# GpSimd converts the sigmoids of a quantised feed-forward layer, VectorE rounds three gate tiles

### What is the reference?

```python
def act_qdq(x):
    qmax = 2.0 ** (ACT_BITS - 1) - 1.0
    scale = jnp.maximum(jnp.max(jnp.abs(x)) / qmax, 1e-12)
    return jnp.clip(jnp.round(x / scale), -qmax - 1.0, qmax) * scale

def fixed_qdq_u16(x):
    scale = 1.0 / 65536.0
    return jnp.clip(jnp.round(x / scale), 0.0, 65535.0) * scale
...
x = act_qdq(x)
up = act_qdq(x @ lpbq_dequant(w_up).T)
gate = act_qdq(x @ lpbq_dequant(w_gate).T)
sig = fixed_qdq_u16(jax.nn.sigmoid(gate))
gate = act_qdq(gate * sig)
o = act_qdq(gate * up)
return o @ lpbq_dequant(w_down).T
```

### What does the change do?

- GpSimd no longer rounds gate tiles 0 and 1. It converts the sigmoids of tiles 0 to 5 to integers; each conversion from the third part on waits until VectorE has made the product of the part before. VectorE converts those of tiles 6 and 7 itself.
- VectorE rounds gate tiles 0, 1 and 5; ScalarE rounds 2, 3, 4, 6 and 7 (before: 2 to 7).
- Tile 7 is taken in two halves, as tile 0 was.
- VectorE takes up 14 instead of 6 maxima of up before K_H. The largest gate of tile 7 (`take_top`) is found after the product of tile 0 instead of before it.
- Absolute product tiles: VectorE makes 1 and 2 (before: 2), ScalarE 0, 3, 4, 5, 6 at other places in its order, one place earlier for tile 0; tile 7 is made by ScalarE in four quarters between the absolute halves of up.
- GpSimd rounds all products before it rounds any of up.

```diff
--- before.py
+++ after.py
@@ -36,15 +36,16 @@
 
 
     UPS_BY_TILE = (2, 4, 6, 8, 10, 12, 14, 16)
-    UMAX_BY_TILE = (1, 2, 3, 3, 4, 5, 6, 6)
+    UMAX_BY_TILE = (1, 3, 5, 7, 9, 11, 14, 14)
     SPREAD_H_AT = 18
     UMAX_FROM_PS = NPAIR * T - 2
 
-    POOL_TILES = 2
-    HABS_AFTER_COPY = {0: 17, 1: 18, 3: 20, 4: 21, 5: 22, 6: 22}
-    HABS_AFTER_UABS = {7: 6}
-    HABS_AFTER_UMAX = {2: 19}
-    ABS_ORDER = [*HABS_AFTER_COPY, *HABS_AFTER_UABS]
+    VECTOR_TILES = (0, 1, 5)
+    SCALAR_TILES = (2, 3, 4, 6, 7)
+    HABS_AFTER_COPY = {0: 16, 3: 19, 4: 20, 5: 21, 6: 22}
+    LAST_HABS_AFTER = (3, 6, 9, 12)
+    HABS_AFTER_UMAX = {1: 17, 2: 18}
+    ABS_ORDER = [*HABS_AFTER_COPY]
     TOP_AT = 3
     ACT_BLOCKS = 3
 
@@ -145,7 +146,8 @@
 
 
         gring = [gint[:, :, :].rearrange("p a n -> p (a n)"), gbuf[:, WN:TI].bitcast(I16)]
-        parts = [(0, 0, HALF), (0, HALF, HALF)] + [(t, 0, TI) for t in range(1, T)]
+        parts = [(0, 0, HALF), (0, HALF, HALF)] + [(t, 0, TI) for t in range(1, T - 1)] + [(T - 1, 0, HALF), (T - 1, HALF, HALF)]
+        upto = [sum(p[0] <= t for p in parts) for t in range(T)]
         NPART = len(parts)
 
         def gpart(n):
@@ -207,7 +209,7 @@
         gmax_ok, umax_ok = sem("gmax_ok"), sem("umax_ok")
         gtop_ok, top_ok, topi_ok, topsig_ok, neg_ok = (sem(n) for n in ("gtop_ok", "top_ok", "topi_ok", "topsig_ok", "neg_ok"))
         kg_ok, kh_ok, ku_ok = sem("kg_ok"), sem("kh_ok"), sem("ku_ok")
-        gint2_ok = sem("gint2_ok")
+        gint2_ok, sigq2_ok = sem("gint2_ok"), sem("sigq2_ok")
         gint_ok, sig_ok, sigq_ok, h_ok = (sem(n) for n in ("gint_ok", "sig_ok", "sigq_ok", "h_ok"))
         spilled = sem("spilled")
         reload = [sem(f"reload{i}") for i in range(T - KEEP)]
@@ -338,9 +340,12 @@
             quantise_weight(2)
 
 
-            pool.wait_ge(kg_ok, 1)
-            for n in range(POOL_TILES + 1):
-                pool.tensor_scalar(rpart(n), gpart(n), col(K_G), -1.0, ALU.mult, ALU.mult).then_inc(gint2_ok, 1)
+            for n in range(upto[T - 2]):
+                pool.wait_ge(sig_ok, n + 1)
+                if n >= 2:
+                    pool.wait_ge(h_ok, n)
+                pool.tensor_scalar(gpart(n).bitcast(I32), gpart(n), SIG_STEPS, SIG_STEPS - 1.0, ALU.mult, ALU.min)\
+                    .then_inc(sigq_ok, 1)
 
 
             def round_h(t):
@@ -366,14 +371,10 @@
                     at_ += n
 
             pool.wait_ge(kh_ok, 1)
-            for t in range(T - 2):
+            for t in range(T):
                 round_h(t)
             pool.wait_ge(ku_ok, 1)
-            round_u(0)
-            round_h(T - 2)
-            round_u(1)
-            round_h(T - 1)
-            for t in range(2, T):
+            for t in range(T):
                 round_u(t)
 
         @block.scalar
@@ -465,16 +466,16 @@
 
             def round_gate(t):
 
-                act.wait_ge(h_ok, t)
-                act.activation(rpart(t + 1), gpart(t + 1), ACT.Copy, scale=col(NK_G)).then_inc(gint_ok, 1)
+                act.wait_ge(h_ok, upto[t - 2])
+                act.activation(gring[t % 2], gtile(t), ACT.Copy, scale=col(NK_G)).then_inc(gint_ok, 1)
 
             def gate_sigmoid(n):
 
                 t = parts[n][0]
-                if t < POOL_TILES:
-                    act.wait_ge(gint2_ok, n + 1)
+                if t in VECTOR_TILES:
+                    act.wait_ge(gint2_ok, sum(p[0] in VECTOR_TILES for p in parts[:n + 1]))
                 else:
-                    act.wait_ge(gint_ok, t - POOL_TILES + 1)
+                    act.wait_ge(gint_ok, SCALAR_TILES.index(t) + 1)
                 if t == T - 1:
                     act.wait_ge(gtop_ok, T)
                 act.activation(gpart(n), rpart(n), ACT.Sigmoid, scale=col(NS_G)).then_inc(sig_ok, 1)
@@ -489,13 +490,13 @@
 
             ups = 0
             act.wait_ge(neg_ok, 2)
-            gate_sigmoid(0)
             for t in range(T):
-                gate_sigmoid(t + 1)
+                for n in range(upto[t - 1] if t else 0, upto[t]):
+                    gate_sigmoid(n)
                 while ups < UPS_BY_TILE[t]:
                     copy_up(ups)
                     ups += 1
-                if POOL_TILES <= t + 1 < T:
+                if t + 1 in SCALAR_TILES:
                     round_gate(t + 1)
                 if t == TOP_AT:
                     act.wait_ge(top_ok, 1)
@@ -504,11 +505,11 @@
                     act.wait_ge(topi_ok, 1)
                     act.activation(top[:, T:T + 1], topi[:, :], ACT.Sigmoid, scale=col(NS_G)).then_inc(topsig_ok, 1)
             while ups < T * NPAIR:
-                copy_up(ups)
-                ups += 1
                 for t, after in HABS_AFTER_COPY.items():
                     if after == ups:
                         abs_h(t)
+                copy_up(ups)
+                ups += 1
 
 
             act.wait_ge(pair_sb, 3 + 2 * T * NPAIR)
@@ -520,9 +521,12 @@
                 if n >= 2:
                     act.wait_ge(omax_ok, n - 1)
                 act.activation(ua[n % 2].bitcast(I32), half_of(t, half), ACT.Abs, scale=col(K_U)).then_inc(uabs_ok, 1)
-                for i, after in HABS_AFTER_UABS.items():
-                    if after == n + 1:
-                        abs_h(i)
+                if n in LAST_HABS_AFTER:
+                    lo = TI // 4 * LAST_HABS_AFTER.index(n)
+                    act.wait_ge(hq_ok, T - 1)
+                    act.wait_ge(habs_ok, len(ABS_ORDER))
+                    act.activation(habs(T - 1)[:, lo:lo + TI // 4], gtile(T - 1)[:, lo:lo + TI // 4], ACT.Abs, scale=col(K_H))\
+                        .then_inc(habs_ok, 1)
 
 
             def widen(t, s, cuts=CUTS):
@@ -695,9 +699,14 @@
             dve.wait_ge(kg_ok, 1)
             dve.tensor_scalar(col(NK_G), col(K_G), -1.0, None, ALU.mult).then_inc(neg_ok, 1)
             dve.tensor_scalar(col(NS_G), col(S_G), -1.0, None, ALU.mult).then_inc(neg_ok, 1)
-            take_top(T - 1)
-            dve.wait_ge(gtop_ok, T)
-            dve.reduce_max(top[:, T:T + 1], top[:, 0:T], AX.X).then_inc(top_ok, 1)
+            dve.wait_ge(neg_ok, 1)
+
+            def round_gate(n):
+
+                dve.tensor_scalar(rpart(n), gpart(n), col(NK_G), 1.0, ALU.mult, ALU.mult).then_inc(gint2_ok, 1)
+
+            for n in range(upto[1]):
+                round_gate(n)
 
 
 
@@ -716,16 +725,27 @@
 
             def take_h(n):
                 gt = gpart(n)
-                dve.wait_ge(sig_ok, n + 1)
-                dve.tensor_scalar(gt.bitcast(I32), gt, SIG_STEPS, SIG_STEPS - 1.0, ALU.mult, ALU.min).then_inc(sigq_ok, 1)
-                dve.wait_ge(sigq_ok, n + 1)
+                if n < upto[T - 2]:
+                    dve.wait_ge(sigq_ok, n + 1)
+                else:
+                    dve.wait_ge(sig_ok, n + 1)
+                    dve.tensor_scalar(gt.bitcast(I32), gt, SIG_STEPS, SIG_STEPS - 1.0, ALU.mult, ALU.min).then_inc(sigq2_ok, 1)
+                    dve.wait_ge(sigq2_ok, n - upto[T - 2] + 1)
                 dve.tensor_tensor_reduce(out=gt, in0=gt.bitcast(I32), in1=rpart(n), scale=1.0, scalar=0.0,
                                          op0=ALU.mult, op1=ALU.max, accum_out=mx2[:, n:n + 1]).then_inc(h_ok, 1)
 
             taken = 0
-            take_h(0)
             for t in range(T):
-                take_h(t + 1)
+                for n in range(upto[t - 1] if t else 0, upto[t]):
+                    take_h(n)
+                if t == 0:
+                    take_top(T - 1)
+                    dve.wait_ge(gtop_ok, T)
+                    dve.reduce_max(top[:, T:T + 1], top[:, 0:T], AX.X).then_inc(top_ok, 1)
+                if 1 < t + 2 < T and t + 2 in VECTOR_TILES:
+                    dve.wait_ge(h_ok, upto[t])
+                    for n in range(upto[t + 1], upto[t + 2]):
+                        round_gate(n)
                 while taken < UMAX_BY_TILE[t]:
                     take_umax(taken)
                     taken += 1
@@ -763,6 +783,8 @@
                     dve.wait_ge(habs_ok, ABS_ORDER.index(t) + 1)
                 if t in HABS_AFTER_UMAX:
                     dve.wait_ge(habs2_ok, list(HABS_AFTER_UMAX).index(t) + 1)
+                if t == T - 1:
+                    dve.wait_ge(habs_ok, len(ABS_ORDER) + 2 * (n % 2) + 2)
                 dve.wait_ge(uabs_ok, n + 1)
                 if n >= 2:
                     dve.wait_ge(omax_ok, n - 1)
```

### What does the profiler show before the change?

One profiled execution on the slowest core, in us unless ns is written; L12 is line 12 of the kernel. 1 busy time (PEld: TensorE's weight loads), 2 busy tenths in 40 slices (PEclk: granted clock), 3 DMA queues, 4 the chain that ended last, 5 costly groups with the idle time before them and its releaser, 6 DMA issues. The chain is left out here.

```text
span 377.9 us, 3146 instructions
## 1 busy us (share of the span) xinstructions
PE 321.7 (85%) x958; PEld 167.3 (44%) x958; DVE 273.2 (72%) x325; ACT 197.3 (52%) x180; POOL 100.5 (27%) x62
## 2 busy tenths in 40 slices
PE   7987686899999999999999999940017999999997
PEld 6655463844444444444444334410016444444445
DVE  0397999999996657569996889988798855555111
ACT  2354765613332433419999987888984433333300
POOL 0456635103940000023000006829991000000000
PEclk9898999999999999999999999995555999999999
DMA  5994000000000000000423300053460033333221
GB/s 158 370 330 174 1 0 1 2 2 0 0 0 0 0 0 0 2 1 42 196 95 167 167 0 0 2 203 131 167 254 24 1 111 111 111 111 107 85 87 56
DMA packets 11581, 30.85 MB, mean 82 GB/s; under 512 B 1048, under 2 KB 6960, under 8 KB 10800
## 3 DMA queue, kind: packets, MB, share of 16 engines
q1 hardware_dynamic: 11568, 30.70, 22.3%
HBM read 20.21 MB, written 10.49 MB: 81 GB/s over the span
## 5 line engine op out<-in xcount | busy, mean ns | idle before, releaser
L921 PE MATMUL ps<-ubuf,wuT 128*128 (+1 forms) x192 | 84.0, 594 | 0.9 <-ACT ubuf L464 0.9
L921 PE MATMUL ps<-ubuf,gbuf 128*128 128x512 f32 (+1 forms) x192 | 83.1, 593 | 0.7 <-DVE ubuf L668 0.7
L966 PE MATMUL ps<-ubuf,wdT 128*128 128x512 f32 x168 | 74.0, 603 | 1.0 <-ACT ubuf L532 1.0
L921 PEld LDWEIGHTS ps<-ubuf,wuT 128*128 128x128 f32 x192 | 35.9, 190 | 47.3 <-issue 44.6
L441 ACT ACTIVATE gbuf<-ps 128x1024 f32 (+1 forms) x24 | 24.6, 1023 | 60.8 <-PE ps L921 60.8
L921 PEld LDWEIGHTS ps<-ubuf,gbuf 128*128 128x128 f32 x192 | 36.1, 190 | 44.9 <-issue 44.4
L966 PEld LDWEIGHTS ps<-ubuf,wdT 128*128 128x128 f32 x168 | 32.5, 194 | 41.9 <-issue 41.4
L554 DVE TENSOR_REDUCE mx<-gbuf (+1 forms) x24 | 28.7, 1214 | 20.4 <-ACT gbuf L441 20.4
L822 PE MATMUL ps<-ident 128*128 128x128 f32 x90 | 15.6, 343 | 29.7 <-DVE mx L769 28.0
L351 POOL TENSOR_SCALAR gbuf<-gbuf,sc 128x3072 int16<-128x3072 f32 x8 | 22.6, 2825 | 58.1 <-DVE sc L574 55.8
L791 DVE SCALAR_TENSOR_TENSOR gbuf<-ps,sc,gbuf 128x1024 f32<-128x1024 f32 x7 | 9.0, 1284 | 38.8 <-PE ps L966 38.8
(11 more groups left out here) (94 smaller groups left out, 428.5 us busy)
## 6 DMA issues: line engine op xcount, KB each, us to landing
up_spill<-ubuf SPq DMA_DIRECT2D x4, 1536.0 KB, 5.0
gbuf<-in_x SPq DMA_DIRECT2D x8, 512.0 KB, 6.1
gbuf<-in_x_turned SPq DMA_DIRECT2D x8, 512.0 KB, 3.7
out<-gbuf SPq DMA_DIRECT2D x7, 512.0 KB, 2.9
ubuf<-up_spill SPq DMA_DIRECT2D x2, 1536.0 KB, 7.9
gbuf<-up_spill SPq DMA_DIRECT2D x4, 768.0 KB, 5.4
gbuf<-in_L_cond_down_w SPq DMA_DIRECT2D x8, 128.0 KB, 4.2
gbuf<-in_L_cond_up_w SPq DMA_DIRECT2D x8, 128.0 KB, 4.3
```

The source lines that it names most:

```text
L921: ins = pe.matmul(ps[:, j, :], wT[:, I * c + P * j:I * c + P * (j + 1)], ubuf[:, bass.ds(TE * position + S * c, S)], start=c == 0, stop=c ...
L966: ins = pe.matmul(ps[:, 2 * s + c, :], wdT[:, H * j + P * c:H * j + P * (c + 1)], oq32[s][:, S * j:S * (j + 1)], start=j == 0, stop=j == I ...
```

### How fast was the old version?

| | before |
|---|---|
| time, median of 3 runs (lowest to highest) | 380.56 us (379.33 to 380.92) |
| time of the profiled execution | 379.64 us |
| its span | 377.9 us |
| TensorE matmul busy | 321.7 us (85%) |
| VectorE busy | 273.2 us (72%) |
| ScalarE busy | 197.3 us (52%) |
| GpSimd busy | 100.5 us (27%) |
| VectorE maxima of up (L554 from ubuf, mean of 31) | 1177 ns |
| VectorE's waits for sigmoids (L720) | 5.3 us in 4 waits |
| ScalarE absolute tiles of the products (L488, mean of 7) | 2849 ns |
| ScalarE absolute halves of up (L522, mean of 12) | 1540 ns |

### What was predicted before the run?

TensorE's nearly pauseless up projection, cut by two scale reductions for which VectorE is late, was taken as the bound. Scale of up +0.6 us and the quarters -0.6 us cancel: 379.7 us, 8 in 10 between 377.0 and 382.8.

### Faster or slower?

The kernel now needs 14.4% more time.

| | before | after |
|---|---|---|
| time, median of 4 runs each | 379.94 us (378.88 to 380.92) | 434.58 us (433.55 to 436.48) |
| time of the profiled execution | 379.64 us | 434.41 us |
| its span | 377.9 us | 432.6 us |

The ratio of the times is 1.1444, with a 95% interval of 1.1391 to 1.1498: the change costs 54.6 us.

The account below looks back on a forecast made before the run.

Parts of the forecast that it names:

- GpSimd, which needs 2.83 us a tile: Before the scale of the products: VectorE's products wait for GpSimd's sigmoid conversions, priced at 2.83 us a tile.
- the way to a slower end that was named: GpSimd's conversions and VectorE's products delay each other by 0.5 us in each of six tiles: 383 us; slower had chance 0.21.
- Scale of the products about 0.7 us later: Up projection: VectorE has some 4 us more work, regains 5.3 us of sigmoid waits, but waits for GpSimd; +0.7 us.
- A lag of VectorE that turns into another wait before the scale of up: Between both scales: VectorE's 4.23 us lag gives way to ScalarE's late copies, stalling TensorE 1.6 us; scale of up 0.6 us later.
- The last absolute tile in quarters, a gain of 0.6 us: After the scale of up: VectorE's 2.44 us wait goes, four quarters give back about 1.8 us, a gain of 0.6 us.

### Why was the prediction wrong?

**The main cause.** The conversion multiplies by 65536 and then takes the min with 65535. With this min one instruction of GpSimd takes 10.52 us for a tile of 128x3072; with a multiplication in its place it takes 2.75 us, and the kernel 382.0 us instead of 434.6 us. The same price came with f32 output (10.52 us, 434.0 us) and with the min ahead of the multiplication (10.52 us, 433.5 us); set into GpSimd's rounding of two gate tiles in the kernel before, it took that kernel from 380.2 to 396.1 us. The conversions stand one behind the other on the path to the scale of the products, with VectorE's products between them, so the price is paid in full for each tile: that stretch grew from 61.7 to 115.2 us, and with the multiplication it is 62.4 us. GpSimd converts seven tiles (0 to 6); 7.8 us more for each would be 54 us, an estimate, and the two runs differ by 52.8 us in this stretch.

**The step that failed: "GpSimd, which needs 2.83 us a tile".** This was read from GpSimd's rounding of a gate tile in the kernel before, an instruction of the same name, the same number of elements and the same f32 input, but with two multiplications. The profile's row names neither of the two operations, and the forecast took the row for the price of any pair. The term was mis-sized by 7.7 us for each full tile. All of the range (377.0 to 382.8 us) hung on it, and the way to a slower end that was named (GpSimd and VectorE holding each other up by 0.5 us a tile, 383 us) did not touch it. The Trainium skill's "GPSIMD Engine Reference", section "4.1 Engine selection", calls GpSimd's one-input work roughly line-rate; at the clock that its section "1. Specifications" states, 3072 elements would be 2.56 us, an estimate from that page of the Trainium skill. The runs agree for two multiplications (2.75 us) and not where one operation is a min (10.52 us); the measurement decides.

**Scale of the products about 0.7 us later: the number came out with the right price, the sum behind it did not.** With a multiplication instead of the min this stretch was 62.40 us against 61.65 us, 0.75 us more. But the forecast took seven conversions off VectorE (tiles 0 to 5, 10.5 us), and the change takes off eight (tiles 0 to 6, 12.3 us at 1.75 us a tile): VectorE had 2.4 us more to do by the forecast's own prices, not 4.2 us. And for VectorE's waits for GpSimd it left about 1.8 us (what takes 4.2 less 5.3 us up to 0.7 us), where the run with the multiplication has 4.5 us. Besides, GpSimd's rounding had held up one of VectorE's conversions by 2.1 us in the kernel before, and its conversion holds up one of VectorE's products by 1.2 us with the multiplication; the forecast had neither. 2.4 - 5.3 + 4.5 - 2.1 + 1.2 gives the 0.7 us. That the forecast's terms give it too is luck. With all conversions put back on VectorE it was 68.9 us and the kernel took 388.0 us: GpSimd at 2.75 us a tile would save the new order 6 us, at 10.52 us it costs it 47 us.

**A lag of VectorE that turns into another wait before the scale of up: the number came out, by another wait than the forecast's.** The forecast had TensorE stall for 1.6 us behind ScalarE's first absolute tile. TensorE's last six pairs did take 22.68 us instead of 20.77 us in the kernel after, but the trace has no wait of its matmuls for ScalarE in them (its weight loads waited 0.40 us once). TensorE had just waited 11.09 us for VectorE, and its clock was 0.50 of full speed, its lower level of 1.2 GHz, in the first 3.44 us of the pairs and 0.87 in the next 1.60 us, which comes to 1.9 us lost; in the kernel before, after a wait of 0.78 us, it was 1.00. With the multiplication, after a wait of 3.25 us, it was 0.50 for 5.5 us and the pairs took 23.54 us; there it was ScalarE that waited for TensorE, 0.5 us. That VectorE's last maxima would wait for ScalarE's copies was right (4.4 us in three waits with the multiplication). The wait behind the pairs fell from 4.23 to 2.25 us, and the two scales stood 25.2 us apart, forecast 25.5 us: close by luck, as the lost clock took the place of the stall.

**The last absolute tile in quarters, a gain of 0.6 us: held in kind.** One wait of 2.44 us became four that sum to 2.1 us (0.53, 0.53, 0.53 and 0.52 us), where 1.8 us were forecast; the stretch from the scale of up to that of the output was 0.4 us shorter in the kernel after and 0.7 us shorter in the run with the multiplication.

**The sum with the right price.** The forecast was 379.7 us; with the multiplication the kernel took 382.0 us, still 2.1 us over the kernel before. Behind the scale of the gate the trace of that run has 0.75 us more, then 0.27 and 0.69 us less, and 0.97 us more after the last scale. The other 2.5 us of the two spans' difference lie ahead of the scale of the gate, where the change does nothing: 1.1 us are there by the first 17 us, and 1.4 us come between 71 and 76 us. In the latter TensorE's clock differs: from 70 to 74 us it was granted 0.61 of full speed on the mean, so for the larger part its lower level of 1.2 GHz instead of 2.4, after TensorE had been busy for 1.64 of the 4 us before; in the trace of the kernel before it was granted 1.00, after 2.74 of 4 us. But the kernel before with only the min in its rounding, the same program up to there, was granted 0.82 in this stretch, after 3.01 of 4 us, and has the same 1.4 us, so this is no mark of the change. The traced run was also 1.0 us above the median of its ten. Whether the 2.1 us belong to the change or to such differences ahead of it stays open.

### What carries over to other kernels?

A duration may be carried from one row to another only if the operations inside are the same: the row of a two-operation instruction shows shapes and types, not which operations it has, so look in the source for both. On GpSimd leave a min out of a long elementwise instruction, or leave it to VectorE, where the same multiply and min took 1.75 us a tile. And when work is moved to an engine that hands its result back for each tile, write down the loop of both engines: here each tile cost the full sum of 10.5 and 3.4 us, since every conversion waited for the product before.

### What did the runs show of the hardware?

- A multiplication paired with a min takes GpSimd 3.8 times as long as two multiplications (10.52 against 2.75 us for 3072 elements a partition), with the min in either place and with f32, 16-bit or 32-bit output. A multiplication paired with an addition is not dear: the kernel before has such a pair at 1.47 us for half a tile. Why the min costs so much no run shows.
- While GpSimd works in SBUF, some instructions of VectorE stand still. In the kernel before with the min in GpSimd's rounding, VectorE's product of half a tile lasted 9.45 us instead of 1.76 us, until GpSimd's rounding was nearly done. The trace of the kernel before has a smaller case: VectorE's first conversion of half a tile took 3.09 us beside GpSimd's rounding, and the next 0.95 us without it. In the kernel after the product of the first half tile came first (1.76 us, undisturbed), and GpSimd's second conversion took 6.95 us instead of the 5.26 us that half of a tile's 10.52 us would be, an estimate; the full conversion that started 0.1 us behind one of VectorE's roundings (1.82 us) took 12.08 us. A product of a single element to a partition took 5.45 us in the kernel after during a conversion, and 0.16 us in the run with all conversions on VectorE. VectorE's maxima ran beside the conversions at their usual pace (2.34 us for two). The Trainium skill's "SBUF — State Buffer", section "SBUF: two separate sides", calls the pair of ports that VectorE and GpSimd share an exclusive lock: whichever starts first keeps it for its whole instruction, against VectorE's instructions with two SBUF inputs among others. The trace agrees in kind: the 9.45 us product and the 6.95 us conversion are the two sides of it. It does not agree to the end of the instruction: that product ended 1.0 us before GpSimd's rounding, and the single-element product 2.6 us before GpSimd's conversion.
